# The key norm's guard as a minimum inside VectorE's unit-key instruction, and the last step's statistics on VectorE

**Trace summary.** One profiled execution on the slowest core, in us unless ns is written; L12 is line 12 of the kernel. 1 busy time (PEld: TensorE's weight loads), 2 busy tenths in 40 slices (PEclk: granted clock), 3 DMA queues, 4 the chain that ended last, 5 costly groups with the idle time before them and its releaser, 6 DMA issues.

```text
span 629.1 us, 11811 instructions
## 1 busy us (share of the span) xinstructions
PE 604.0 (96%) x3280; PEld 516.2 (82%) x3281; DVE 541.5 (86%) x1008; ACT 475.2 (76%) x1053; POOL 530.0 (84%) x616
## 2 busy tenths in 40 slices
PE   6999999999997899999999999999879999999997
PEld 4878998989876688888888888887658989899896
DVE  6999999998878999999999999999969878788673
ACT  5767676777565798988898988988777777767662
POOL 1779888897847899999999999999927998988863
PEclk9999999999998899999999999999999999999999
DMA  7740000000000000000000000000001122110221
GB/s 240 235 161 2 1 2 0 0 0 2 2 0 1 1 2 0 1 2 0 0 0 0 0 0 0 0 0 2 1 2 34 34 68 68 34 67 33 68 68 67
DMA packets 19283, 18.79 MB, mean 30 GB/s; under 512 B 1328, under 2 KB 19248, under 8 KB 19248
## 3 DMA queue, kind: packets, MB, share of 16 engines
q1 hardware_dynamic: 19248, 18.36, 8.9%
HBM read 9.97 MB, written 8.39 MB: 29 GB/s over the span
## 4 chain that ended last, share of the span: by engine, by line
POOL 28%; PE 26%; issue 13%; ACT 1%; DVE 1%; POOLq 0%
PE bank L1307 13%; PE bank L1355 8%; POOL kact L287 7%; POOL bhalf L280 7%; POOL rhalf L298 6%; POOL ret L305 6%; PE bank L1328 2%; POOL bhalf L278 1%; PE bank L1485 1%; POOL rhalf L296 1%; PE bank L1374 1%; POOL xk_lo L312 0%; ACT xn L825 0%; PE bank L1475 0%; POOLq L35 0%
## 5 line engine op out<-in xcount | busy, mean ns | idle before, releaser
L1440 PE MATMUL bank<-wkv_centred,m_xnT 128*128 128x256 f32 x512 | 123.5, 385 | 3.7 <-DVE khat L649 3.7
L1355 PE MATMUL bank<-wffn,kact 128*128 128x256 f32 x512 | 116.5, 380 | 0.7 <-DVE wkv_centred L403 0.6
L1440 PEld LDWEIGHTS bank<-wkv_centred,m_xnT 128*128 128x128 f32 x512 | 98.6, 194 | 18.8 <-issue 4.7
L1355 PEld LDWEIGHTS bank<-wffn,kact 128*128 128x128 f32 x512 | 95.0, 190 | 13.4 <-DVE wkv_centred L403 1.0
L312 POOL TENSOR_TENSOR xk_lo<-xk,xk_hi 128x1024 fp32r<-128x1024 f32 x30 | 71.1, 2369 | 39.6 <-ACT xk_hi L841 39.6
L1162 POOL TENSOR_TENSOR res<-res,gating_buffers 128x1024 f32 (+1 forms) x31 | 74.7, 2410 | 13.3 <-DVE gating_buffers L453 13.0
L655 DVE TENSOR_TENSOR xn<-bank,khat 128x1024 f32<-128x1024 f32 x64 | 77.9, 1219 | 1.3
L655 DVE TENSOR_TENSOR gating_buffers<-bank,khat 128x1024 f32<-128x1024 f32 x64 | 77.8, 1217 | 0.0
L1155 POOL TENSOR_TENSOR xr_lo<-xr,xr_hi 128x1024 fp32r<-128x1024 f32 x30 | 71.2, 2374 | 1.3
L1485 PE MATMUL bank<-wo_centred,normedT 128*128 128x256 f32 x256 | 65.6, 385 | 2.4 <-ACT normedT L998 1.3
L1307 PE MATMUL bank<-wffn_hi,xr_hi 128*128 128x256 f32 x240 | 67.5, 281 | 0.0
(11 more groups left out here) (143 smaller groups left out, 1580.3 us busy)
## 6 DMA issues: line engine op xcount, KB each, us to landing
res<-x SPq DMA_DIRECT2D x15, 512.0 KB, 4.3
out<-res SPq DMA_DIRECT2D x15, 512.0 KB, 2.9
res<-x SPq DMA_DIRECT2D x2, 256.0 KB, 2.9
out<-res SPq DMA_DIRECT2D x2, 256.0 KB, 2.1
wffn<-w_k SPq DMA_DIRECT2D x1, 256.0 KB, 4.7
wffn<-w_r SPq DMA_DIRECT2D x1, 256.0 KB, 5.7
wo<-w_o SPq DMA_DIRECT2D x1, 256.0 KB, 5.9
wffn<-w_v SPq DMA_DIRECT2D x1, 256.0 KB, 6.2
```

Of the source, the lines that this page charges most:

```text
L1355: last = nc.tensor.matmul(dst[:, i, :], x[:, f, i * P:(i + 1) * P], wffn[:, w, f, :], start=f == 0, stop=f == FC - 1)
L1440: last = nc.tensor.matmul(dst[:, i, :], m_xnT[:, f, i * P:(i + 1) * P], wkv_centred[:, f, col:col + D], start=i == 0 and f == 0, stop=f == ...
```

**Starting point.**

| | before |
|---|---|
| time, median of three | 634.93 us (631.97 to 635.07) |
| profiled execution, its time and its span | 631.17 us, span 629.1 us |
| busy over the span: TensorE, VectorE, ScalarE, GpSimd | 96%, 86%, 76%, 84% |
| chain that ended last, by engine | GpSimd 28%, TensorE 26%, issue 13%, ScalarE 1%, VectorE 1% |
| clamp pass on ScalarE (`above`) | 32 times, median 387 ns |
| last memory step: GpSimd's last total (`ret`) | 458.37 to 459.10 us |
| key work of the last feed-forward block's second step begins on TensorE | 476.73 us |

**Reference program.**

```python
def memory(x):                                  # on the layer norm of x
    keys = (x @ Wk.T + bk).reshape(B, L, 64, 4)
    knorm = norm(keys, axis=-1, keepdims=True)
    keys = keys / maximum(knorm, 1e-12)         # NORM_EPS: the guard
    values = (x @ Wv.T + bv).reshape(B, L, 64, 4)
    bound = quat_mul(values, keys)
    memory = cumsum(bound, axis=1)
    retrieved = quat_mul(memory, quat_conj(keys)).reshape(B, L, 256)
    retrieved = retrieved / sqrt(positions)
    normed = layernorm(retrieved) * ln_g + ln_b
    return x + (normed @ Wo.T + bo)

def ffn(x):                                     # x_prev is x one token earlier
    r = sigmoid((mu_r*x + (1-mu_r)*x_prev) @ W_r.T)
    k = (mu_k*x + (1-mu_k)*x_prev) @ W_k.T
    return r * (square(relu(k)) @ W_v.T)

x = x + 0.5 * ffn(layernorm(x))
x = x + memory(layernorm(x))
x = x + 0.5 * ffn(layernorm(x))
```

**Change tried.** In every memory step the clamp pass on ScalarE goes, and the root is taken of the bare sum. The guard moves behind the reciprocal: VectorE's unit-key instruction takes the smaller of the inverse norm and 1/NORM_EPS and multiplies the keys by it. For this it is a scalar_tensor_tensor in place of a tensor_tensor, and `khat` lies component first, with the pair's two tiles side by side in each component; the products read it through a changed view. For the last memory step alone, the mean and the variance of the retrieved tiles come from VectorE's batch-norm instructions, placed ahead of the feed-forward block's own statistics, and ScalarE takes only the root. Two small constants of the clamp are no longer filled by GpSimd.

```diff
 # VectorE
-                    need(dve, m["above_done"], s)
+                    need(dve, m["knorm_done"], s)
                     nc.vector.tensor_reduce(ksum[:, :, :], ksq[:, :, :, :], mybir.AxisListType.X, ALU.add).then_inc(m["ksum_done"], 1)
...
-                    nc.vector.tensor_tensor(khat[:, b, :, :].rearrange("p t (c n) -> p t c n", n=Q),
-                                            keys.rearrange("p t (n c) -> p t c n", n=Q),
-                                            kinv[:, :, :].unsqueeze(2).to_broadcast([P, 2, 4, Q]), ALU.mult).then_inc(m["khat_done"], 1)
+                    nc.vector.scalar_tensor_tensor(khat[:, b, :].rearrange("p (c m) -> p c m", c=4),
+                                                   kinv[:, :, :].rearrange("p t n -> p (t n)").unsqueeze(1).to_broadcast([P, 4, P]),
+                                                   1.0 / NORM_EPS, keys_flat.rearrange("p (m c) -> p c m", c=4),
+                                                   ALU.min, ALU.mult).then_inc(m["khat_done"], 1)
...
-                        khat[:, b, i, :].rearrange("p (b n) -> p b n", n=Q).unsqueeze(1).to_broadcast([P, 4, 4, Q]),
+                        khat[:, b, :].rearrange("p (c t n) -> p t c n", t=2, n=Q)[:, i, :, :].unsqueeze(1).to_broadcast([P, 4, 4, Q]),
...
+                def last_moments():
+                    for i in range(2):
+                        dve.wait_ge(ret_done[i], MS)
+                        nc.vector.bn_stats(last_st[:, i, :], ret[:, 1, i, :]).then_inc(m["last_st_done"], 1)
+                    dve.wait_ge(m["last_st_done"], 2)
+                    for i in range(2):
+                        last = nc.vector.bn_aggr(last_mv[:, i, :], last_st[:, i, :])
+                    last.then_inc(m["last_mv_done"], 1)
...
             first_mix_receptance()
+            last_moments()
             stats_of(0, 1, last_scales)
 # ScalarE
+                def last_std():
+                    act.wait_ge(m["last_mv_done"], 1)
+                    for i in range(2):
+                        last = nc.scalar.activation(n_std[:, 1, i:i + 1], last_mv[:, i, 1:2], ACT.Sqrt,
+                                                    bias=eps_pos[:, NT - 2 + i:NT - 1 + i])
+                    last.then_inc(m["std_done"], 1)
...
-                    nc.scalar.activation(above[:, :, :], ksum[:, :, :], ACT.Relu, bias=minus_least[:, :]).then_inc(m["above_done"], 1)
-                    act.wait_ge(m["above_done"], s + 1)
                     need(act, m["kinv_done"], s)
-                    nc.scalar.activation(knorm[:, :, :], above[:, :, :], ACT.Sqrt, bias=least[:, :]).then_inc(m["knorm_done"], 1)
+                    nc.scalar.activation(knorm[:, :, :], ksum[:, :, :], ACT.Sqrt).then_inc(m["knorm_done"], 1)
...
             first_relus()
-            ret_means(NP - 1, 1)
-            ret_squares(NP - 1, 1)
-            std(NP - 1, 1)
+            last_std()
             ret_normalize(NP - 1, 1)
 # GpSimd
-                nc.gpsimd.memset(least[:, :], NORM_EPS ** 2)
-                nc.gpsimd.memset(minus_least[:, :], -NORM_EPS ** 2)
```

More of the change, by code:

```diff
@@ L132, in macaron @@
         eps_tile = sb("eps_tile", [P, CT])
-        least = sb("least", [P, 1])
-        minus_least = sb("minus_least", [P, 1])
         spare = sb("spare", [P, 1])
@@ L173, in macaron @@
         n_spread = sb("n_spread", [P, 2, 2, D])
+        last_st = sb("last_st", [P, 2, STAT])
+        last_mv = sb("last_mv", [P, 2, 2])
         n_std = sb("n_std", [P, 2, 2])
@@ L179, in macaron @@
         ksum = sb("ksum", [P, 2, Q])
-        above = sb("above", [P, 2, Q])
         knorm = sb("knorm", [P, 2, Q])
         kinv = sb("kinv", [P, 2, Q])
-        khat = sb("khat", [P, 2, 2, D])
+        khat = sb("khat", [P, 2, 2 * D])
         bprod = xn[:, :, :, :].rearrange("p i t (c n) -> p i (t c) n", n=Q)
@@ L202, in macaron @@
         t_bank = bank[0][:, 0, :].rearrange("p (f t) -> p f t", f=FC)
+        keys_flat = bank[0][:, 1, :]
         keys = bank[0][:, 1, :].rearrange("p (t n) -> p t n", t=2)
@@ L245, in macaron @@
         ffn_sems = [{n: sem(f"f{i}_{n}") for n in FFN_SEMS} for i in range(2)]
-        MEM_SEMS = ["x_st_done", "x_mv_done", "x_moments_done", "x_var_done", "x_power_done", "x_std_done", "x_rstd_done", "x_shift_done", "x_scales_done", "x_gain_done", "mean_done", "squares_done", "std_done", "rstd_done", "xn_done", "T_done", "xnT_done",
-                    "res_done", "K_done", "V_done", "ksq_done", "ksum_done", "above_done", "knorm_done",
+        MEM_SEMS = ["x_st_done", "x_mv_done", "x_moments_done", "x_var_done", "x_power_done", "x_std_done", "x_rstd_done", "x_shift_done", "x_scales_done", "x_gain_done", "mean_done", "squares_done", "last_st_done", "last_mv_done", "std_done", "rstd_done", "xn_done", "T_done", "xnT_done",
+                    "res_done", "K_done", "V_done", "ksq_done", "ksum_done", "knorm_done",
                     "kinv_done", "khat_done", "normed_done", "nT_done", "normedT_done", "O_done", "x_done"]
@@ L735, in steps @@
                     rounds(dve, NP, 2, 2, lambda j, has: body(j, has, next_stats, next_scales, next_keys), 4)
+                def last_moments():
[6 more added lines that the diff above has]
+                    last.then_inc(m["last_mv_done"], 1)
                 def last_scales():
                     ln_inverse(NP - 1, 1)
-                return x_variance, x_scales, x_gains, first_inverse, first_bind, steps, store_x, last_scales
+                return x_variance, x_scales, x_gains, first_inverse, first_bind, steps, store_x, last_moments, last_scales
             first_stats, stats_of, memory_stats, ffn_steps, last_gating, _, begin = ffn(0)
-            x_variance, x_scales, x_gains, first_inverse, first_bind, mem_steps, store_x, last_scales = mem()
+            x_variance, x_scales, x_gains, first_inverse, first_bind, mem_steps, store_x, last_moments, last_scales = mem()
             scales_by_root, first_difference, first_mix_key, first_mix_receptance = begin
@@ L1055, in steps @@
                     rounds(act, NP, 2, 2, lambda j, has: body(j, has, next_root, next_normalize, next_evict), 1)
-                return first_normalize, evict_xT, first_keys, steps, ret_means, ret_squares, std, ret_normalize, evict_nT
+                return first_normalize, evict_xT, first_keys, steps, last_std, ret_normalize, evict_nT
             act.wait_ge(consts_pool, POOL_CONSTS)
@@ L1061, in _ @@
             normalize, keep_moments, evict_xT, key_high, receptance_high, ffn_steps, root, normalize_by_tile, _ = ffn(0)
-            first_normalize, memory_evict_xT, first_keys, mem_steps, ret_means, ret_squares, std, ret_normalize, evict_nT = mem()
+            first_normalize, memory_evict_xT, first_keys, mem_steps, last_std, ret_normalize, evict_nT = mem()
             root(0)
```

**Forecast.** GpSimd was taken to set the pace in the memory's steady steps, leaving gains only at its ends: 1.8 + 0.4 and at most 0.1 us from the fills, 2.3 us, giving 632.6 us, range 629.4 to 635.2.

**Effect.** Change in run time: -0.7%.

| | before | after |
|---|---|---|
| median, beside each other | 633.84 us (631.97 to 635.07, 5 executions) | 629.24 us (628.79 to 630.30, 5 executions) |
| ratio, after to before | | 0.993, 95% interval 0.9908 to 0.9953 |
| profiled execution, its time and span | 631.17 us, span 629.1 us | 628.79 us, span 627.1 us |
| busy: TensorE, VectorE, ScalarE, GpSimd | 96%, 86%, 76%, 84% | 97%, 87%, 73%, 84% |

The change makes the kernel 0.7% faster. So the two traces can show only half of the gain.

A forecast was written before the change was run, and what follows sets the result against it.

The forecast's parts named there:

- The total: Whole kernel: 2.3 us or 0.36% gained, to 632.6 us, with 629.4 to 635.2 as the range.
- within half a per cent: Whole kernel: the outcome that the time changes by less than half a per cent; chance 0.60.
- the less likely of the two good outcomes: Whole kernel: the outcome "faster"; chance 0.32.
- The clamp off the path in the steady steps, since GpSimd sets the pace: Memory's steady steps: removing ScalarE's clamp pass, 32 times 0.39 us, gains almost nothing, as GpSimd is busy 99.36 of 100 us.
- The unit-key instruction at 0.74 us against 0.69: VectorE, each memory step: the new instruction costs 0.05 us more, well inside its slack of about 0.7 us a step.
- The way to be slower: Unit keys: a broadcast minimum running 1.2 us makes each of 32 steps 0.5 us later, near 648 us; chance of slower 0.08.
- 0.4 us at the first key norm: Start of the memory block: VectorE idles 0.90 us for the first root; dropping the clamp there gains about 0.4 us.
- 1.8 us at the memory's end, which lasts: Last retrieved tiles: statistics on VectorE start the scaling 1.8 us sooner, and the gain should last to the kernel's end.
- At most 0.1 us from the two fills: GpSimd's two constant fills for the clamp: dropping them gains at most 0.1 us.

**Why the direction was right and the size half.**

Main cause. The gain is made by the last memory step's statistics on VectorE: with these alone the kernel took 629.95 us beside 634.1 (ratio 0.9937, interval 0.9920 to 0.9954), with the key norm's guard alone 633.1 us (0.9993, interval 0.9981 to 1.0005). They gain in two ways. The chain becomes 2.05 us shorter: from the last block's first key matmul to its second step's key work it takes 19.59 us instead of 21.64. And TensorE's wait on that chain, 2.34 us before and 0.27 after, is no longer followed by a stretch at half the clock, which lengthened the same passage to 23.30 and 24.50 us in two of the four profiles that had this wait; none of the three profiles with the statistics on VectorE shows such a stretch there. With the statistics left on ScalarE and only five matmuls of zeros, whose results nobody reads, put into the wait, the ratio was 0.9982 (0.9965 to 0.9999), and with the guard moved as well 0.9966 (0.9952 to 0.9980). The clock falls at the program's start too in some executions, but that is not where the gain comes from: the kernel with the statistics alone starts with the same instructions as the kernel before and gains, while the one with the guard alone starts like the kernel after and gains nothing.

Point by point:

- *The total.* Forecast were 2.3 us, to 632.6 us, in a range of 629.4 to 635.2, with "within half a per cent" as the likeliest outcome. Measured were 4.6 us between the medians (629.24 beside 633.84), 0.7%, so the less likely of the two good outcomes came; 629.24 us itself lies 0.2 us under the range's low end. The direction was right, the size half.
- *The clamp off the path in the steady steps, since GpSimd sets the pace.* Right: the pass of 0.39 us went 32 times, ScalarE became 7.2 us less busy from 300 to 400 us, GpSimd stayed at 99.4 of 100 us, and the guard alone gave no measurable gain.
- *The unit-key instruction at 0.74 us against 0.69.* Too high by the 0.05: it measured 0.689 us against 0.691. The way to be slower, a minimum that runs as long as a product of twice the size, did not happen.
- *0.4 us at the first key norm.* Too high, in the same two traces: the reciprocal came 0.52 us sooner after the key sum (1.06 us instead of 1.58), but the gating product behind it then waited 0.21 us for TensorE's value matmuls, and the first unit keys came 3.36 instead of 3.53 us after the sum, 0.17 us sooner. The step passed over the second wait that stood behind the first.
- *1.8 us at the memory's end, which lasts.* Right as far as the trace goes, slightly low: the scaling was forecast 1.8 us sooner and came 1.93 us sooner by the clock of the two traces, although the last block's first key matmul stood 0.13 us later in the trace after; on the passage it is 2.05 us. It lasted to the end: from the second step's key work to the end it takes 152.4 us before and 152.3 after.
- *At most 0.1 us from the two fills.* TensorE's first matmul starts at 3.74 instead of 3.83 us. Whether these 0.09 us reach the end no run shows.
- *The step that failed.* The main term of the sum, 1.8 us at the memory's end, was too small by half: the statistics alone measured about 4.0 us. The 1.8 us were read from one trace of an execution of 631.17 us, while the median before stood at 634.93, and its clock of 1.00 behind TensorE's wait was taken for every execution's. The 3.8 us between the two were in the table and were not asked about. What the term left out is the clock drop behind the wait: 1.7 and 2.9 us where a profile shows it, 1.1 and about 1.7 us in the medians when matmuls of zeros alone prevent it. It is not all of the 3.8 us: in a third profile of the kernel before, an execution of 634.62 us, 1.66 us lie in the passage, and 1.84 us go back to a clock drop at the program's start, which the change does not touch.

The Trainium skill (TensorE: Matmul & The Clock Gate, Part 1: The HAM clock gate, the activity monitor that gates TensorE's clock) says that this gate is either at half or at full rate, and that how long a kernel's first matmuls run at the lower rate varies from run to run, as the monitor does not start with the kernel. The traces agree on the first: the clock is 0.50 or 1.00 wherever a stretch lies on one side of a step. On the second they show such variation further on too: the same wait of 2.34 us is followed by a drop in one profile of the kernel before and by none in two. The same page (HAM oscillation) tells of a kernel in which a wait between bursts of matmuls throttles the next burst, over and over; here it is one wait on one chain, with the clock at 0.50 from 464 to 470 us in the profile of the kernel with the guard alone.

What stays open: 2.05 us of chain and 1.1 to 1.7 us of clock make 3.2 to 3.8 us, where the statistics alone measured about 4.0; the intervals, some 1 us wide on each side, cover the difference. How often the drop comes is known only by its traces in the times: 7 of 17 executions of the kernel before took longer than the slowest of the 12 with five matmuls beside them (633.69 us), and 9 of 11 with the guard alone took longer than the slowest of the 12 with guard and five matmuls (632.92 us).

**What to carry to other kernels.**

A wait of TensorE on the critical chain can cost more than its length, as the work behind it may run at half the clock, here 1.7 or 2.9 us more behind a wait of 2.34 us. Shortening the wait then pays twice, and matmuls of zeros that end inside it pay the second part alone (sized too long, here nine for five, they cost what they save). Before a sum is built from one trace, compare that execution's time with the median; where it lies well under, the executions that make up the median hold something that this trace does not show. A pass on an engine that has time to spare, the clamp, was worth nothing measurable though it ran 32 times, while the passes that run once, at the joint between two stages, were worth 0.6%.

**What the runs showed of the hardware that was not expected.**

- A wait of 2.3 us is followed by up to almost 7 us at half the clock in some executions and by none in others, though the wait is equally long to 0.01 us: with the guard alone the clock is 0.66 on average from 462 to 472 us.
- The clock also falls in some executions at the program's beginning, which the change does not touch, though no wait of TensorE there after its first matmul is longer than 1.35 us: the mean clock from 10 to 20 us is 1.00, 0.83 or 0.66 (at 0.66 the first block's eight key matmuls take 5.49 to 5.68 us instead of 3.67), and the last block's first key matmul then starts at 454.3 to 455.1, 455.2 to 456.0 or 456.9 to 457.4 us. It moves that start by up to 3 us. In all ten profiles the clock falls once or twice between 190 and 212 us too, in the memory's first steps. That leaves little trace: from the first key sum to the last block's first key matmul it takes 275.8 to 276.5 us in every one.
- ScalarE's root over 128x128 takes 294 ns with no bias operand and 402 ns with one read from a tile, so the dropped guard saved 0.11 us there beside its own 0.39 us pass.
